# Starting the first attention quad inside the weight preparation of a fused decoder

## The diff under test

- The loads are put in another order: the constants and the four weight blocks of the first attention first, then the first eight sequences of `x`, then the feed-forward weights, the other weights, and the rest of `x`. The broadcast biases are issued after ScalarE's first copy of turned weights.
- The preparation gets, in each engine's stream, the head of the first quad (up to the split parts and the first transposed keys) and the normalisation, transposition and query products of the second.
- The constant fills of the value buffers, the copy of the half-precision identity and the reordering of the query and key weights stand earlier.
- The preparation's own buffers lie behind those of the first stage, and its PSUM banks are others, so that both can be live at once.
- The end of the preparation no longer waits for GpSimd's bias rows.
- The stage's loop over the quads is as before; it begins after the pieces that moved.

```diff
@@ -505,15 +506,22 @@
                 if p:
                     residual(p)
 
-            first = Quad(1, 0)
-            statistics(first)
-            blank(dve, 0, sem["zeros"])
-            normalise(first, None)
+            segments(dve, N_QUADS, segment, led=True)
+            dve.wait_ge(sem["x_out"], 1 + UNIT * N_QUADS)
+
+        def lead_first():
+            deviations(first)
+            newton(False)
+            newton(False)
             dve.wait_ge(sem["ones"], 2)
-            segments(dve, N_QUADS, segment)
-            dve.wait_ge(sem["x_out"], 1 + UNIT * N_QUADS)
-
-        return dict(run=run)
+            values_copy(first)
+            newton(True)
+            scale(first)
+            rest(first, 0)
+            rest(first, 1)
+
+        return dict(run=run, blank=lambda: blank(dve, 0, sem["zeros"]), statistics=lambda n: statistics(quads[n]),
+                    normalise=lambda n: normalise(quads[n], None), first=lead_first)
 
     def gpsimd(pool):
...
@@ -539,16 +547,17 @@
             stage.enter(pool)
 
             def segment(c, h, p, l):
+                if h and not l:
+                    pool.wait_ge(core.opened, 2)
                 if p:
                     for m in range(4):
                         mask(p, m)
-                if c:
+                if c and p:
                     halves(c)
                     second_rest(c)
                 if l:
                     ln.rsqrt(pool, l)
                 elif h:
-                    pool.wait_ge(core.opened, 2)
                     after["roots"](0)
                 elif c:
...
-            ln.rsqrt(pool, Quad(1, 0))
-            blank(pool, 1, sem["zeros1"])
-            segments(pool, N_QUADS, segment)
-
-        return dict(run=run)
+            segments(pool, N_QUADS, segment, led=True)
+
+        def lead_parts():
+            halves(first)
+            second_rest(first)
+
+        return dict(run=run, blank=lambda: blank(pool, 1, sem["zeros1"]), roots=lambda n: ln.rsqrt(pool, quads[n]),
+                    parts=lead_parts)
...
-            first = Quad(1, 0)
-            input_copy(first, None)
+            segments(act, N_QUADS, segment, led=True)
+
+        def lead_first():
             queries_copy(first, 0)
-            segments(act, N_QUADS, segment)
-
-        return dict(run=run)
+            queries_copy(first, 1)
+            squares(first)
+
+        return dict(run=run, input=lambda n: input_copy(quads[n], None), first=lead_first,
+                    queries=lambda: queries_copy(second, 0))
...
-            first = Quad(1, 0)
-            turn_input(first)
-            queries(first, 0)
-            queries(first, 1)
-            segments(pe, N_QUADS, segment)
-
-        return dict(run=run)
+            scores(first, 0, None)
+            pe.wait_ge(sem["qk_evac"], second.at + UNIT)
+            keys(first, 1)
+            pe.wait_ge(sem["kqT"], first.at + UB)
+            keys(first, 2)
+            segments(pe, N_QUADS, segment, led=True)
+
+        def lead_input(n):
+            if n:
+                pe.wait_ge(sem["qk_evac"], second.at)
+            turn_input(quads[n])
+
+        def lead_keys():
+            pe.wait_ge(sem["v_evac"], first.at + UNIT)
+            keys(first, 0)
+
+        return dict(run=run, input=lead_input, queries=lambda n, k: queries(quads[n], k), values=lambda: values_in(first),
+                    keys=lead_keys)
...
     core.wq16 = core.sb("wq16", [P, 12 * P], BF16)
     core.alpha = core.sb("alpha", [P, 3])
     core.free = nc.sbuf_base
+    core.place(core.free + A0_BYTES)
     stage = Stage(core, "su", 0, None)
-    sem = sems(stage, "", "q_in w_in small_in raw_in zero consts T_ps T_copied fold_ps max_ps diag max_bc ident16 "
+    sem = sems(stage, "", "lead_in qkT q_in w_in small_in raw_in zero consts T_ps T_copied fold_ps max_ps diag max_bc ident16 "
...
-    loads, w_loads, q_loads = [], [], []
+    loads, lead_loads, w_loads, q_loads = [], [], [], []
+    TURN_BANKS, WQ_BANKS, ROW = (2, 4), (2, 6, 7), P
...
+            (lead_loads if k < 4 else w_loads).append((raw[:, k * P:(k + 1) * P], inp[src][r:r + P, c0:c0 + P]))
...
-    q_loads.append((const[:], inp["const"]))
+    lead_loads.insert(0, (const[:], inp["const"]))
...
+        for dst, src in lead_loads:
+            sp.dma_start(dst, src).then_inc(sem["lead_in"], 16)
+        rows_of_x(0).then_inc(core.x_first, 16)
         for dst, src in q_loads:
             sp.dma_start(dst, src).then_inc(sem["q_in"], 16)
         for dst, src in w_loads:
             sp.dma_start(dst, src).then_inc(sem["w_in"], 16)
...
+        pool.wait_ge(core.opened, 1)
+        lead["blank"]()
...
-        pool.wait_ge(sem["q_in"], N_Q)
+        pool.wait_ge(sem["lead_in"], N_LEAD)
         for k in range(2):
             r = slice(64 * k, 64 * k + 64)
             link(pool.tensor_scalar(core.far[r, :], core.ident[r, r], FAR[k], None, ALU.mult), 2 + k)
+        lead["roots"](0)
+        lead["roots"](1)
         pool.wait_ge(sem["small_in"], N_IN)
...
         three_rows(core.bo_rows, core.b["l0x_bo"], 4)
+        lead["parts"]()
         pool.wait_ge(sem["bvo"], 1)
         three_rows(core.bvo_rows, core.b["x_bvo"], 11)
 
-    def scalar(act):
+    def scalar(act, lead):
...
+        def turned(k):
+            n = min(4, n_blocks - 4 * k) * P
+            act.wait_ge(sem["T_ps"], k + 1)
+            act.copy(wT[:, 4 * k * P:4 * k * P + n], psum[:, TURN_BANKS[k % 2], 0:n]).then_inc(sem["T_copied"], 1)
+
         act.wait_ge(sem["zero"], 1)
         for dst, src in row_loads:
             act.dma_start(dst, src).then_inc(sem["raw_in"], 16)
+        turned(0)
         for dst, src in loads:
             act.dma_start(dst, src).then_inc(sem["small_in"], 16)
-
+        act.wait_ge(core.opened, 1)
+        lead["input"](0)
+        lead["first"]()
+        lead["input"](1)
...
-        for k in range((n_blocks + 3) // 4):
-            n = min(4, n_blocks - 4 * k) * P
-            act.wait_ge(sem["T_ps"], k + 1)
-            act.copy(wT[:, 4 * k * P:4 * k * P + n], psum[:, k % 2, 0:n]).then_inc(sem["T_copied"], 1)
+        for k in range(1, (n_blocks + 3) // 4):
+            turned(k)
...
+        lead["queries"]()
         for k in range(3):
             act.wait_ge(sem["qT_ps"], k + 1)
             act.copy(core.wq16[:, 4 * k * P:4 * (k + 1) * P],
-                     psum[:, k % 2, :].bitcast(BF16)[:, 0:4 * P]).then_inc(sem["done"], 1)
-
-    def tensor(pe):
-        pe.wait_ge(sem["q_in"], N_Q)
+                     psum[:, WQ_BANKS[k], :].bitcast(BF16)[:, 0:4 * P]).then_inc(sem["done"], 1)
+
+    def tensor(pe, lead):
...
+        def turn(k):
+            if k >= 2:
+                pe.wait_ge(sem["T_copied"], k - 1)
+            for j in range(4 * k, min(4 * k + 4, n_blocks)):
+                ins = pe.transpose(psum[:, TURN_BANKS[k % 2], (j % 4) * P:(j % 4 + 1) * P], raw[:, j * P:(j + 1) * P],
+                                   core.ident)
+            ins.then_inc(sem["T_ps"], 1)
+
+        pe.wait_ge(sem["lead_in"], N_LEAD)
+        turn(0)
+        lead["input"](0)
+        pe.wait_ge(sem["qkT"], 1)
+        lead["queries"](0, 0)
         pe.wait_ge(sem["max"], 1)
         pe.transpose(psum[0:3, 3, 0:P], mx[:], core.ident).then_inc(sem["max_ps"], 1)
         pe.wait_ge(sem["diag"], 1)
         pe.wait_ge(sem["consts"], 1)
         pe.matmul(psum[:, 3, 0:3], core.ones[0:3, :], diag[0:3, 0:3], start=True, stop=True).then_inc(sem["max_bc"], 1)
+        lead["queries"](0, 1)
+        lead["values"]()
+        lead["input"](1)
+        lead["queries"](1, 0)
         pe.wait_ge(sem["w_in"], N_W)
-        for k in range((n_blocks + 3) // 4):
-            if k >= 2:
-                pe.wait_ge(sem["T_copied"], k - 1)
-            for j in range(4 * k, min(4 * k + 4, n_blocks)):
-                ins = pe.transpose(psum[:, k % 2, (j % 4) * P:(j % 4 + 1) * P], raw[:, j * P:(j + 1) * P],
-                                   core.ident)
-            ins.then_inc(sem["T_ps"], 1)
+        for k in range(1, (n_blocks + 3) // 4):
+            turn(k)
...
+        lead["queries"](1, 1)
+        lead["keys"]()
         for k in range(3):
             pe.wait_ge(sem["wq_ready"], k + 1)
             pe.wait_ge(sem["ident16"], 1)
-            if k >= 2:
-                pe.wait_ge(sem["done"], k - 1)
             for j in range(4):
-                ins = pe.transpose(psum[:, k % 2, :].bitcast(BF16)[:, j * P:(j + 1) * P],
+                ins = pe.transpose(psum[:, WQ_BANKS[k], :].bitcast(BF16)[:, j * P:(j + 1) * P],
...
+    def vector(dve, lead):
         dve.memset(rows[:], 0.0).then_inc(sem["zero"], 1)
+        dve.wait_ge(core.opened, 1)
+        lead["blank"]()
+        lead["statistics"](0)
+        dve.wait_ge(sem["T_copied"], 1)
+        for k in range(2):
+            ins = dve.tensor_copy(core.w["l0_qkT"][:, k * C:(k + 1) * C].rearrange("p (g half e) -> p half g e", g=4, half=2),
```

(70 more changed lines are left out.)

## The computation

```python
x = x + L0_attn(layernorm(x))        # 16 heads of 8; this block is the one that starts earlier
x = x + L0_xattn(layernorm(x), ctx, ctx, group_prob, mask)
x = x + L0_ffn(layernorm(x))         # weights fake-quantised to NVFP4 (block scales from max |w|)
x = x + L1_attn(layernorm(x))
x = x + L1_xattn(layernorm(x), ctx)
x = x + L1_ffn(layernorm(x))         # mixture of 8 experts, top 2

# L0_attn
q, k, v = heads(x @ w_q.T), heads(x @ w_k.T), heads(x @ w_v.T)
q, k = rms_norm(q), rms_norm(k)
scores = 50 * tanh(q @ k.T / sqrt(8) / 50), causal mask
y = softmax(scores) @ v
return merge_heads(y) @ w_o.T
```

## The kernel as it stood

| What | Value |
|---|---|
| Median of 3 runs | 2209.95 us (2208.68 to 2211.06) |
| The profiled execution: its time / its span | 2217.22 us / 2215.5 us |
| TensorE matmul busy | 1800.6 us (81%) |
| VectorE busy | 1725.3 us (78%) |
| ScalarE busy | 1492.5 us (67%) |
| GpSimd busy | 1215.3 us (55%) |
| Mean granted TensorE clock | 0.896 |
| First slice of 40 (55.4 us each): PE, DVE, ACT, POOL | 3, 5, 2, 2 tenths busy |
| Chain of waits that ended last | PE 22%, DVE 2%, ACT 1% of the span, all read in the last stage |

### Its profile

How to read it: one execution, slowest core, us unless ns; L and a number is a source line. 1 busy time by engine, 2 the same in 40 slices (tenths; PEclk the granted TensorE clock), 3 DMA queues, 4 the chain that set the end, 5 groups by cost and what they waited for, 6 DMA issues and landing times. The chain is left out here.

```text
span 2215.5 us, 50879 instructions
## 1 busy us (share of the span) xinstructions
PE 1800.6 (81%) x16165; PEld 1326.4 (60%) x16174; DVE 1725.3 (78%) x4050; ACT 1492.5 (67%) x2635; POOL 1215.3 (55%) x1172
## 2 busy tenths in 40 slices
PE   3777776799999973444488699999979999999998
PEld 2565655566666651222255577777757777777776
DVE  5899998588888869999978668888876666566653
ACT  2788887677777755555468777877736666666665
POOL 2556566588888866887868578888840000000000
PEclk7799998899999985555589899999979999999999
DMA  6000000011111003000000000000000000000000
GB/s 172 1 1 0 0 0 1 10 27 32 23 23 32 18 1 114 0 0 0 1 6 0 7 10 6 9 6 6 1 1 1 10 9 9 0 9 9 9 9 10
DMA packets 63114, 32.45 MB, mean 15 GB/s; under 512 B 27736, under 2 KB 59568, under 8 KB 63024
## 3 DMA queue, kind: packets, MB, share of 16 engines
q1 hardware_dynamic: 60576, 30.42, 5.2%
q10 hardware_dynamic: 2448, 0.90, 0.2%
HBM read 27.12 MB, written 4.19 MB: 14 GB/s over the span
## 5 line engine op out<-in xcount | busy, mean ns | idle before, releaser
L3644 DVE SCALAR_TENSOR_TENSOR m_z<-psum,bias_col,m_hb 128x304 f32<-128x304 f32 x256 | 134.7, 532 | 145.7 <-ACT m_hb L3483 129.1
L224 POOL TENSOR_SCALAR mln_ve<-mln_mv 128x4 f32<-128x4 f32 x16 | 3.8, 238 | 410.3 <-DVE mln_mv L202 410.3
L3483 ACT ACTIVATE m_hb<-psum,bias_col 128x304 f32<-128x304 f32 x256 | 131.2, 512 | 141.1 <-PE psum L3373 139.1
L3376 PE MATMUL psum<-m_xt,w_gate 128*128 128x304 f32 x512 | 175.3, 424 | 6.4 <-DVE m_z L3644 6.0
L3373 PE MATMUL psum<-m_xt,w_fc 128*128 128x304 f32 x512 | 175.9, 425 | 0.6 <-ACT m_xt L3475 0.6
L1542 POOL TENSOR_TENSOR x_gated<-x_score,x_gate 128x1232 f32<-128x1232 f32 x64 | 168.8, 2638 | 10.5 <-ACT x_score L1461 8.4
L3385 PE MATMUL psum<-m_hid,w_proj 128*128 128x304 f32 x512 | 170.2, 419 | 0.0
L1468 ACT COPY x_pT<-psum 77x512 f32<-77x512 f32 x256 | 135.9, 581 | 45.2 <-PE psum L1324 43.7
L523 POOL TENSOR_SCALAR_AFFINE_SELECT a_prob<-a_prob 128x1024 f32<-128x1024 f32 x128 | 137.8, 1099 | 46.8 <-ACT a_prob L579 46.1
L1549 POOL TENSOR_TENSOR x_gated<-x_gated,x_rden 128x1232 f32<-128x1232 f32 x64 | 143.8, 2248 | 34.9 <-DVE x_rden L1644 30.1
L573 ACT ACTIVATE a_prob<-psum 128x1024 f32<-128x1024 f32 x128 | 129.9, 1029 | 48.3 <-PE psum L701 28.4
(11 more groups left out here) (416 smaller groups left out, 5560.8 us busy)
## 6 DMA issues: line engine op xcount, KB each, us to landing
x_ctx<-in_ctx_dram SPq DMA_DIRECT2D x32, 154.0 KB
x_mask<-in_mask_BxSxS_ik_dram SPq DMA_DIRECT2D x64, 77.0 KB, 2.6
x_resident<-in_x_dram SPq DMA_DIRECT2D x8, 512.0 KB, 7.1
out_dram<-x_resident SPq DMA_DIRECT2D x8, 512.0 KB, 3.2
x_gate<-in_fside_BxSxS_dram SPq DMA_DIRECT2D x16, 154.0 KB, 2.5
w_fc<-in_L_ffn_w_c_fc_dram SPq DMA_DIRECT2D x1, 2048.0 KB, 10.0
w_gate<-in_L_ffn_w_gate_dram SPq DMA_DIRECT2D x1, 2048.0 KB, 15.0
const<-in_const_dram SPq DMA_DIRECT2D x1, 607.0 KB, 6.5
```

The source lines that it names most:

```text
L3376: pe.matmul(psum[:, 4 + k % 2, 0:N * K], core.w_gate[:, e, f * P:(f + 1) * P], rhs, start=True, stop=True).then_inc(sem["g_ps"], PER_STEP)
L3483: act.activation(hb[:, k % 2, :], psum[:, 2 + k % 2, 0:N * K], ACT.Identity, bias=bias[:, fcb + k:fcb + k + 1]).then_inc(sem["h"], PER_STEP)
L3644: dve.scalar_tensor_tensor(out=z[:, k % 2, :], in0=psum[:, 4 + k % 2, 0:N * K], scalar=bias[:, gb + k:gb + k + 1], in1=hb[:, k % 2, :], op ...
```

## Forecast, written ahead of the run

Nothing saturated; the first quad's dependent chain delays all later quads, and VectorE fills up. Preparation ends at 33.9 + 14 - 4 + 2 = 46 us, first tanh about 49, saving 15.5 us: 2194.5 us, range 2188 to 2204 us.

## Measured

New time over old: 0.9947, so faster.

The changed kernel is faster. In the timed comparison it took 2205.58 us (median of 11 runs, 2203.84 to 2209.54), and the kernel before took 2216.18 us beside it (median of 11 runs, 2208.68 to 2221.88). The ratio is 0.9947, with a 95% interval of 0.9933 to 0.9962: a gain of 0.53%, or 11.7 us of 2216 (8.4 to 14.8 us by the interval). It is an estimate of its own and not the quotient of the two medians, which lie 10.6 us apart. The profiled execution took 2204.26 us, with a span of 2202.5 us (2215.5 us before).

The account below looks back on a forecast made before the run.

Parts of the forecast that it names:

- one dependent chain: First quad, from normalisation start at 35.37 us to first tanh at 64.50 us: 29 us across five engines, interleaved, not deleted.
- the shift reaches the end almost whole: Whole kernel: every later quad queues behind the first tanh, so its 15.5 us shift was expected almost whole at the end.
- the filling of VectorE: Preparation: VectorE, busy 7.94 and 8.39 us of 10 in the windows shown, is the engine that fills up.
- about 14 us of VectorE work: Before the preparation's end: two quads' statistics and normalisation, RMS factors, value copy, scaling and two remainders add about 14 us.
- 4 us of waits for the bias folds: Preparation on VectorE: about 4 us of the added work replaces waits for the bias folds.
- 2 us of waiting for GpSimd: At the split: GpSimd arrives only after small loads and bias rows, costing VectorE some 2 us of waiting.
- 3 us were forecast: After the preparation's end near 46 us: entry, third quad's statistics and key copy, then first tanh at about 49 us.
- 15.5 us were forecast: First tanh of the first attention stage: from 64.5 to 49 us, 15.5 us saved.
- the 49 us of the forecast: Forecast time of the first tanh, after a preparation ending near 46 us.
- The clock: Granted 0.50 from 50 us and 1.00 from 20 us; left out of the sum, as the denser start should not worsen it.
- The feared longer stretch at the half clock: Slower case: blocked in-order streams gain the head nothing, half clock reaches the loop, about 2216 us; slower by over 0.2%: 0.05.

## Afterwards

### Why the prediction was right or wrong

The main cause of the outcome: the first quad's chain, and the second's up to its query products, now run in the gaps of the preparation instead of behind it. The first tanh of the first attention stage came at 52.2 us instead of 64.5, 12.3 us earlier, and every later quad queues behind it. The timed gain is 0.53% (0.38 to 0.67%), 11.7 us, or 10.6 us between the medians. With the loads, buffers and banks of the change but the head put back behind the preparation, the first tanh stood at 64.9 us and the kernel took 2213.76 us; the whole change took 2205.60 us on the same chip, and the 95% intervals of the two ratios, 0.9963 to 0.9988 and 0.9926 to 0.9954, do not meet.

**Right: direction and mechanism.** The forecast said that the 29 us from the first statistics to the first tanh are one dependent chain, and that interleaving moves it rather than deletes it. VectorE's busy time stayed the same within 0.2%, and the chain's end moved.

**Agrees with the runs, but is not fixed by them: that the shift reaches the end almost whole.** The timed gain of 11.7 us (8.4 to 14.8) agrees with the 12.3 us at the first tanh. The spans of single traces don't decide it: they differ by 13.0 us in one pair of traces and by 6.1 us in another. With the head alone put back, the medians differ by 8.2 us for a tanh that moved by 12.0 us.

**Right: the filling of VectorE.** The forecast added about 14 us of VectorE work, took off 4 us of waits for the bias folds and added 2 us of waiting for GpSimd: 33.9 + 14 - 4 + 2 = 46 us for the end of the preparation. With the bias loads issued by SyncE, which removes the stall told below, VectorE finished the preparation at 44.77 us. In that trace VectorE is busy 31.58 us between its first statistics at 8.80 us and this end. Before, it was busy 18.49 us from its first reduction at 8.86 us to 33.89 us. That is 13.1 us of added work. Its idle time fell from 6.5 to 4.4 us, so 2.1 us of waiting was saved, where 4 - 2 = 2 us was forecast. From the end of the preparation to the tanh 3 us were forecast; 2.8 us were measured, in this kernel (44.77 to 47.53) as in the changed one (49.44 to 52.20).

**Wrong in size: 15.5 us were forecast, 12.3 us came at the first tanh.** The step that failed is the waiting inside the preparation: the sum counts 2 us for GpSimd and nothing for ScalarE. GpSimd's bias rows, which the forecast feared, were done at 31.1 us, and GpSimd then stood idle for 4.75 us before the split of the first quad. VectorE's waits for GpSimd were those of the chain itself, 1.00 us at the split and 0.6 us at the normalisation. The wait that cost time went back to ScalarE, and it was 5.52 us long. The change lets ScalarE issue 16 broadcast bias loads right ahead of the copy of the first turned (transposed) input out of PSUM. TensorE had that input ready at 13.96 us, ScalarE went on issuing until 18.90 us and copied at 19.02 us; the products for the weight maximum stood behind it in TensorE's stream, and VectorE waited for them. So the preparation ended at 49.44 us and not at 46 us. Moving the issue of those loads to SyncE brought the copy to 14.07 us and the first tanh to 47.5 us, 5.3 us earlier than in the changed kernel beside it, and 1.5 us earlier than the 49 us of the forecast. Moving only the maximum ahead on TensorE brought 1.2 us, since VectorE then waited 4.89 us for ScalarE's squares for the RMS factors, which hang on the same copy. The forecast counted on the loads' arrival and left out the time of their issuer.

The Trainium skill, "Trainium Kernel Development and Optimization", section Key Constraints, says that the loads issued by SyncE, ScalarE and GpSimd run on the same 16 DMA engines, and that issuing from several engines only saves the sequencer's issue time. That the engines are the same, no run here tests. On the issue time the traces agree, and they show that it can be worth a lot when it stands ahead of other work: the same 16 loads had occupied ScalarE for 10.8 us, and with SyncE issuing them the first tanh came 5.3 us earlier.

**Wrong: the range.** 2188 to 2204 us was given, and 2205.58 us was measured. The ratio 0.9947 on the 2209.95 us that the forecast started from gives 2198.2 us, inside the range. The kernel before itself took 2216.18 us in the larger set of 11 runs, 6.2 us above the three runs known to the forecast. The measured time lies 11.1 us above the 2194.5 us of the forecast: 6.2 us of that is this starting point, and 15.5 - 10.6 = 4.9 us is the gain that came out smaller between the medians. Either alone would have left the time inside the range (2200.7 and 2199.4 us); together they did not. A range in absolute time has to hold the spread of the kernel before too, and this one was built from the shift alone.

**The clock was rightly left out of the sum.** TensorE was granted 0.50 of full speed, its 1.2 GHz level, from 50 to 60 us in both kernels. In the window from 60 to 70 us it was granted 0.65 and 0.90 in the two traces after, and 0.50 in both before, so the clock began to rise from that level earlier. From 80 to 90 us the traces of the two kernels overlap (0.96 and 0.88 after, 0.81 and 0.96 before). The feared longer stretch at the half clock did not come. The column of the granted clock does not tell the speed of the chain by itself, though. In the trace of buffers, banks and the shorter wait alone it reads 1.00 from 40 to 50 us, where it reads 0.50 before; four query products took 2.08 us in both, and the first tanh came at 64.44 and 64.50 us.

**Open.** The kernel with only the head put back was 0.25% faster than before (0.12 to 0.37%) with a first tanh no earlier. Buffers, banks and the shorter wait alone gave 0.9992 (0.9978 to 1.0006), and the kernel before against itself 0.9998 (0.9985 to 1.0012). The order of the loads and the copies that stand earlier are left by elimination, but the two intervals overlap, no wait in the traces shows how they would act, and neither was tried by itself. So it is shown that the interleaving is a gain; of the 0.53 to 0.60% that the whole change measured, about 0.25 points (0.12 to 0.37) may belong to its other parts.

### What to carry to other kernels

A chain that runs before a pipeline is full delays everything behind it, so laying it into the gaps of an earlier phase is worth, at most, about the shift of its last link (12.3 us here, of which 10.6 to 11.7 us were measured). Sum the work that the busiest engine gains, and then look for the waits that the new order creates. Issuing transfers is work in the issuing engine's stream: count about half a microsecond for each load of that kind, and do not put a series of them ahead of an instruction on which other engines wait. When one small result is late, search all its readers before moving one of them. And measure the kernel before as often as the new one before giving a range in absolute time: here three runs were 6.2 us off eleven.

### What the runs showed of the hardware

- Issuing one broadcast bias load from ScalarE took 0.45 us as a rule, but up to 1.72 us in the changed kernel, 2.16 us with TensorE's products for the weight maximum moved ahead, 2.43 us before the change and 2.75 us with the head put back behind the preparation. At such a moment SyncE's issue was often long too (1.78 us at 12.31 us in the changed kernel, beside ScalarE's 1.72 us at 12.40 us). With all of them on SyncE each of these loads took 0.43 us, but two weight loads behind them took 1.81 us together, with ScalarE issuing nothing. So no run shows that the two issuers slow each other. In the changed kernel the series of 16 took 10.8 us (8.13 to 18.90 us), more than 16 times 0.45 us = 7.2 us.
- In eight traces the first attention stage took between 309.4 and 318.1 us from first to last output, although its loop is the same in all; two traces of the same kernel differ by 2.0 us (before) and 2.5 us (changed). From the last output of the first stage to the last of the second it took 409.5 and 406.0 us in the two traces before, 410.2 and 414.1 us in the two of the changed kernel. What a single trace says about a change of a few microseconds in a loop like this must be checked against that spread.
